# Attention over three packed key planes, batches in turn, the first batch's later layers in fixed slots of the second's attention

## The diff under test

- The loop over units is written out, and the batches come in turn: units 0 to 3 are batch 0, units 4 to 7 batch 1.
- A slot's four heads with their high and low parts (twelve blocks of 32 rows) are laid into three planes of 128 rows, for keys (`kS`) and queries (`qS`); a slot has three score matmuls. ScalarE and VectorE write each key piece once as `k_hi` and `k_lo` (128 partitions), and eight DMAs copy it into the planes; twelve DMAs copy the queries.
- Slots go head group by head group, four key tiles each; values are scaled and mixed once per quarter of a unit.
- Two value pieces of unit 0 move from the prologue into the unit; the first weight load is cut into smaller ones.
- The later layers of batch 0 are put into slots 69 to 127 beside the attention of batch 1, with weight loads of their own; those of batch 1 follow alone. The quantisation of the last weight is spread over earlier slots.

```diff
-PAIRS = TK // UK
-UNITS = B * PAIRS
+UNITS_PER_B = TK // UK
+UNITS = B * UNITS_PER_B
 SLOTS = UT * C
+ALL_SLOTS = SLOTS * UNITS
+QUARTERS = C * UNITS
 QSCALE = float(D) ** -0.5
 LN_EPS = 1e-5
...
+def plan_pieces():
+    plan = {}
+    for u in range(UNITS):
+        if u == 0:
+            plan[slot_of(0, 0, 0)] = ("V", 2, 0)
+            plan[slot_of(0, 0, 2)] = ("V", 3, 0)
+        else:
+            plan[slot_of(u, 0, 0)] = ("K", 2, u)
+            plan[slot_of(u, 1, 0)] = ("K", 3, u)
+        if u + 1 < UNITS:
+            plan[slot_of(u, 1, 0) if u == 0 else slot_of(u, 0, 2)] = ("V", 0, u + 1)
+            plan[slot_of(u, 1, 2)] = ("V", 1, u + 1)
+            plan[slot_of(u, 2, 0)] = ("K", 0, u + 1)
+            plan[slot_of(u, 2, 2)] = ("V", 2, u + 1)
+            plan[slot_of(u, 3, 0)] = ("K", 1, u + 1)
+            plan[slot_of(u, 3, 2)] = ("V", 3, u + 1)
+        if u + 2 < UNITS:
+            for c in range(C):
+                plan[slot_of(u, 2 + c // 2, 2 * (c % 2) + 1)] = ("T", c, u + 2)
+    for r, g in enumerate((33, 49, 65, 81)):
+        plan[g] = ("W", r, None)
+    return plan
+
+
...
+ROWS_OUT = 69
+CROSS = (71, 73)
+RESIDUAL = 75
+NORMALISE = 78
+NORM_T, NORM_T_OUT = 80, 81
+LQK, LQK_OUT = 83, 84
+GQK = (85, 87)
+G_SHIFT, G_EXP, G_SOFT = 89, 90, 91
+LVGV, LVGV_OUT = 93, 94
+DOTS, DOTS_MASK, DOTS_EXP, DOTS_SOFT = 96, 97, 98, 100
+GQ_T, GQ_T_OUT = 99, 100
+DOTS_T, DOTS_T_OUT = 102, 103
+KV, KV_OUT = 104, 105
+HEADS, HEADS_OUT = 107, 108
+SELF = (109, 110)
+FFN_AT = {0: 111, 1: 112, 2: 112, 3: 112, 4: 114}
+FFN_AT.update({FIRST_QUANT + n: 115 + n // 2 for n in range(QUANT_STEPS)})
+QUANT_T, QUANT_T_OUT = 122, 123
+FFN = (124, 125)
...
+        kS = sb("kS", [P, C, PLANES, UK], F32R)
+        k_hi = sb("k_hi", [P, 2, UK], F32R)
+        k_lo = sb("k_lo", [P, 2, UK], F32R)
+
+        qS = sb("qS", [P, C, PLANES, 2 * TQ], F32R)
         v = sb("v", [P, 2, UT, E])
...
+            def move_keys(m, u):
+
+                sp.wait_ge(drained, NUM["K", m, u] + 1)
+                if u:
+                    sp.wait_ge(scored, slot_of(u - 1, m, UT - 1) + 1)
+                n = K_NUM["K", m, u] % 2
+                for plane, first, rows, src in ((0, 0, slice(0, D), k_hi), (0, D, slice(0, D), k_hi),
+                                                (1, 0, slice(D, 3 * D), k_hi), (1, 2 * D, slice(D, 3 * D), k_hi),
+                                                (2, 2 * D, slice(3 * D, P), k_hi), (2, 3 * D, slice(3 * D, P), k_hi),
+                                                (0, 2 * D, slice(0, 2 * D), k_lo), (2, 0, slice(2 * D, P), k_lo)):
+                    size = rows.stop - rows.start
+                    sp.dma_start(kS[first:first + size, m, plane].bitcast(F32), src[rows, n].bitcast(F32)
+                                 ).then_inc(k_moved[m], 16)
+
+            def move_queries(b, ms, signal):
+                for plane, quadrant, head, src in ((0, 0, 0, q_hi), (0, 1, 0, q_lo), (0, 2, 0, q_hi), (0, 3, 1, q_hi),
+                                                   (1, 0, 1, q_hi), (1, 2, 1, q_lo), (1, 1, 2, q_hi), (1, 3, 2, q_lo),
+                                                   (2, 0, 2, q_hi), (2, 1, 3, q_hi), (2, 2, 3, q_hi), (2, 3, 3, q_lo)):
+                    to, rows = slice(D * quadrant, D * quadrant + D), slice(D * head, D * head + D)
+                    cols = slice((head - plane) * TQ, (head - plane + 1) * TQ)
+                    sp.dma_start(qS[to, ms, plane, cols].bitcast(F32), src[rows, b, ms].bitcast(F32)
+                                 ).then_inc(signal, 16)
+
...
+            for m in range(C):
+                move_keys(m, 0)
+            sp.wait_ge(zeroed, 1)
+            sp.wait_ge(q_lo_out, 1)
+            move_queries(0, slice(0, C), q_moved)
+            reload_raw(2)
...
+            def scale(q):
+                u, m = divmod(q, C)
+                pool.wait_ge(summed, q + 1)
                 nc.gpsimd.tensor_tensor(
-                    vn[:, t % 2].rearrange("p (h d) -> p h d", h=H), v[:, b, t].rearrange("p (h d) -> p h d", h=H),
-                    rsums[:, t % 2].unsqueeze(2).to_broadcast([P, H, D]), ALU.mult).then_inc(scaled, 1)
+                    vn[:, q % 2].rearrange("p t (j d) -> p t j d", j=HG),
+                    v[:, u % 2, :, m * P:(m + 1) * P].rearrange("p t (j d) -> p t j d", j=HG),
+                    rsums[:, q % 2].unsqueeze(3).to_broadcast([P, UT, HG, D]), ALU.mult).then_inc(scaled, 1)
+
...
+            def split_K(m, u):
+                n = K_NUM["K", m, u]
+                if n >= 2:
+                    _, m2, u2 = K_ORDER[n - 2]
+                    act.wait_ge(k_moved[m2], 16 * K_COPIES * (u2 + 1))
+                act.wait_ge(piece, NUM["K", m, u] + 1)
+                nc.scalar.activation(k_hi[:, n % 2], bank_of["K", m, u][:], ACT.Identity, bias=bk_col[:, m:m + 1]
+                                     ).then_inc(hi, 1)
 
...
+            for g in range(ALL_SLOTS):
+                q, t = divmod(g, UT)
+                act.wait_ge(maxed, g + 1)
+                if t == 0 and q >= 2:
+                    act.wait_ge(mixed, B + q - 1)
+                for j in range(HG):
+                    ins = nc.scalar.activation(ex[:, q % 2, t, j], score[t][:, j * TQ:(j + 1) * TQ], ACT.Exp,
+                                               bias=negmax[:, t, j:j + 1], accum_out=sums[:, q % 2, t, j:j + 1])
+                ins.then_inc(exped, 1)
+                kind, index, u = PLAN.get(g, (None, None, None))
+                if kind == "K":
+                    split_K(index, u)
+                if kind == "T":
+                    split_T(index, u)
...
+            def scores(g):
+                u, (m, t) = g // SLOTS, divmod(g % SLOTS, UT)
+                if g >= UT:
+                    pe.wait_ge(exped, g - UT + 1)
+                else:
+                    pe.wait_ge(drained, len(PROLOGUE))
+                if t == 0:
+                    pe.wait_ge(k_moved[m], 16 * K_COPIES * (u + 1))
+                    if g == 0:
+                        pe.wait_ge(q_moved, 16 * Q_COPIES)
+                    if u == UNITS_PER_B:
+                        pe.wait_ge(q1_moved[m], 16 * Q_COPIES)
+                k = slice(t * P, (t + 1) * P)
+                for plane in range(PLANES):
+                    ins = nc.tensor.matmul(score[t][:, plane * TQ:(plane + 2) * TQ], kS[:, m, plane, k], qS[:, m, plane],
+                                           start=plane == 0, stop=True, skip_group_check=True)
+                ins.then_inc(scored, 1)
+
+            def mix_tile(q, t):
+                b, m = q // (C * UNITS_PER_B), q % C
+                for j in range(HG):
+                    ins = nc.tensor.matmul(att[b][D * j:D * j + D, m * TQ:(m + 1) * TQ],
+                                           vn[:, q % 2, t, j * D:(j + 1) * D], ex[:, q % 2, t, j],
+                                           start=False, stop=True, skip_group_check=True)
+                return ins
+
+            def mix(q):
+                pe.wait_ge(scaled, q + 1)
+                for t in range(UT):
+                    ins = mix_tile(q, t)
                 ins.then_inc(mixed, 1)
 
...
+            halves = (range(0, C // 2), range(C // 2, C))
+            pe.wait_ge(mixed, B)
+            for g in range(ALL_SLOTS):
+                q, t = divmod(g, UT)
+                scores(g)
+                if g in PLAN:
+                    kind, index, u = PLAN[g]
+                    pe.wait_ge(drained, free_at[PLAN[g]])
+                    if kind == "K":
+                        keys(index, u)
+                    elif kind == "V":
+                        values(index, u)
+                    elif kind == "T":
+                        transposed(index, u)
+                    else:
+                        weight_rows(index)
+                if t == UT - 1 and q:
+                    mix(q - 1)
+                if g in CROSS:
+                    cross(0, halves[CROSS.index(g)])
...
+            for t in range(UT):
+                pe.wait_ge(last_scaled, t + 1)
+                ins = mix_tile(QUARTERS - 1, t)
+            ins.then_inc(mixed, 1)
+
+            cross(1, range(C))
...
+            def drain_K(m, u):
+                dve.wait_ge(hi, HI["K", m, u] + 1)
+                n = K_NUM["K", m, u] % 2
+                nc.vector.scalar_tensor_tensor(k_lo[:, n], bank_of["K", m, u][:], bk_col[:, m:m + 1],
+                                               k_hi[:, n].bitcast(F32), ALU.add, ALU.subtract).then_inc(drained, 1)
+
```

More of the change, by code:

```diff
@@ L33 @@
 ROUND = 1.5 * 2.0 ** 20
[L38 to L58, removed]
@@ L61 @@
[L61 to L74, removed]
@@ L75, with slot_of @@
[L75 to L77 removed]
+PLANES = 3
+K_COPIES = 8
+Q_COPIES = 12
+WARM_UP = 10
+def slot_of(u, m, t):
+    return SLOTS * u + C * m + t
+def plan_pieces():
[20 more added lines that the diff above has]
+    return plan
@@ new lines @@
+PLAN = plan_pieces()
```

(234 more changed lines are left out.)

856 lines of the change are left out of this document (314 added, 542 removed).

## The program it belongs to

```python
# B=2, T=128, E=512, context 2048, 16 heads of 32
q = layernorm(x) @ Wq + bq ; k, v = split(ctx @ Wkv + bkv)
scores = einsum('bhqd,bhkd->bhqk', q, k) / sqrt(32)
attn = softmax(scores, axis=2)      # over the QUERIES, so each key row is normalised by itself
x = x + einsum('bhqk,bhkd->bhqd', attn, v) @ Wo + bo
# layer 2: 4 heads of causal local attention, 12 heads of blocked linear attention, @ Wo + bo
x = x + self_attention(layernorm(x))
# layer 3: rows and weight quantised to an FP6 grid in blocks of 32
x = x + dequant(fp6(layernorm(x))) @ dequant(fp6(weight)).T + bias
```

## Baseline

| | |
|---|---|
| time | 399.89 us |
| span of the profiled execution | 396.8 us |
| TensorE busy | 370.9 us (93%) |
| VectorE busy | 264.5 us |
| ScalarE busy | 271.0 us |
| GpSimd busy | 54.4 us |
| 512 exponentials, first to last start | 53.5 to 331.4 us |
| all DMA | 20.19 MB, mean 51 GB/s |
| chain that ended last | TensorE 78%, VectorE 10%, ScalarE 5% |

### Profiler output for the unedited kernel

How to read it: one execution, slowest core, us unless ns; L and a number is a source line. 1 busy time by engine, 2 the same in 40 slices (tenths; PEclk the granted TensorE clock), 3 DMA queues, 4 the chain that set the end, 5 groups by cost and what they waited for, 6 DMA issues and landing times.

```text
span 396.8 us, 7972 instructions
## 1 busy us (share of the span) xinstructions
PE 370.9 (93%) x2771; PEld 293.8 (74%) x2771; DVE 264.5 (67%) x449; ACT 271.0 (68%) x1173; POOL 54.4 (14%) x58
## 2 busy tenths in 40 slices
PE   7679999999999999999999999999998997999946
PEld 6468788888888888888888888888886684545322
DVE  1865857778656776786676679756688562544891
ACT  2346759879888987888798889878899795231000
POOL 4350001111201211111111012111112121100310
PEclk9969999999999999999999999999999999999969
DMA  7930300011002000200110020003000830000001
GB/s 291 356 148 0 106 2 1 2 63 47 0 2 107 2 0 0 106 0 0 54 51 0 0 106 0 0 0 106 1 2 2 291 134 2 0 1 2 0 0 53
DMA packets 8116, 20.19 MB, mean 51 GB/s; under 512 B 1440, under 2 KB 1440, under 8 KB 7072
## 3 DMA queue, kind: packets, MB, share of 16 engines
q1 hardware_dynamic: 5984, 17.83, 12.6%
q10 hardware_dynamic: 2112, 2.10, 1.6%
HBM read 19.40 MB, written 0.52 MB: 50 GB/s over the span
## 4 chain that ended last, share of the span: by engine, by line
PE 78%; DVE 10%; ACT 5%; issue 4%; POOL 2%; DVEq 0%; POOLq 0%; ACTq 0%
PE score L661 8%; PE proj L584 8%; PE proj L585 7%; PE proj L586 7%; PE att L646 7%; PE proj L574 7%; PE proj L575 7%; PE proj L576 7%; PE score L662 7%; ACT ex L483 3%; PE proj L565 3%; PE score L624 2%; PE score L827 1%; PE proj L737 1%; DVE xn L849 1%
## 5 line engine op out<-in xcount | busy, mean ns | idle before, releaser
L483 ACT ACTIVATE ex<-score,negmax 128x128 f32<-128x128 f32 x512 | 181.8, 379 | 42.3 <-DVE negmax L959 41.1
L959 DVE TENSOR_REDUCE negmax<-score 128x4 f32<-128x512 f32 x128 | 87.8, 688 | 63.1 <-PE score L662 62.3
L483 ACT ACTIVATION_READ_ACCUMULATOR ex<-score,negmax 128x1 f32 x512 | 110.5, 217 | 0.0
L661 PE MATMUL score<-q_hi,kT 128*128 128x256 f32 x256 | 71.1, 303 | 0.0
L372 POOL TENSOR_TENSOR vn<-v,rsums 128x512 f32<-128x512 f32 x31 | 32.8, 1058 | 263.6 <-DVE rsums L964 263.6
L662 PE MATMUL score<-q_lo,kT 128*128 128x256 f32 x256 | 65.4, 281 | 0.0
L574 PE MATMUL proj<-ctxT_hi,wkv_hi 128*128 128x512 f32 x128 | 52.0, 406 | 3.4 <-DVE ctxT_lo L900 2.6
L435 ACT ACTIVATE kT<-proj,bk_col 64x512 fp32r<-64x512 f32 x64 | 44.0, 687 | 16.3 <-PE proj L576 10.4
L661 PEld LDWEIGHTS score<-q_hi,kT 128*128 128x128 f32 x256 | 48.2, 188 | 8.7 <-issue 6.2
L909 DVE SCALAR_TENSOR_TENSOR kT<-proj,bk_col,kT 64x512 fp32r<-64x512 f32 x64 | 48.0, 750 | 6.3 <-ACT kT L435 4.6
L575 PE MATMUL proj<-ctxT_lo,wkv_hi 128*128 128x512 f32 x128 | 51.5, 403 | 0.0
(11 more groups left out here) (172 smaller groups left out, 428.2 us busy)
## 6 DMA issues: line engine op xcount, KB each, us to landing
raw<-in_ctx SPq DMA_DIRECT2D x8, 1024.0 KB, 4.8
ex<-in_L_xattn_Wkv ACTq DMA_DIRECT2D x2, 1024.0 KB, 16.4
v<-in_L_xattn_Wq SPq DMA_DIRECT2D x1, 1024.0 KB, 11.5
fw<-in_L_ffn_weight SPq DMA_DIRECT2D x1, 1024.0 KB, 16.1
raw<-in_L_xattn_Wo SPq DMA_DIRECT2D x1, 1024.0 KB, 5.4
over_wkv<-in_L_attn_Wq SPq DMA_DIRECT2D x1, 1024.0 KB, 5.3
over_wkv<-in_L_attn_Wk SPq DMA_DIRECT2D x1, 1024.0 KB, 7.8
over_wkv<-in_L_attn_Wv SPq DMA_DIRECT2D x1, 1024.0 KB, 10.3
```

The lines of the kernel that those rows point to most:

```text
L483: ins = nc.scalar.activation(ex[:, t % 2, h], score[m][:, j * TQ:(j + 1) * TQ], ACT.Exp, bias=negmax[:, m, j:j + 1], accum_out=sums[:, t % ...
L661: nc.tensor.matmul(heads, kT[:, b, m, pair, k], q_hi[:, b, m, pair], start=True, stop=False)
L959: nc.vector.tensor_reduce(negmax[:, m], score[m][:].rearrange("p (j q) -> p j q", j=HG), AX.X, ALU.max, negate=True).then_inc(maxed, 1)
```

## Measured

Run time went up by 9.0%.

The changed kernel takes 434.57 us (median of 4 runs, 432.54 to 436.37) against 399.82 us: the ratio is 1.0899, 95% interval 1.0868 to 1.0931. It is 34.8 us slower where 385 us was predicted.

What follows compares the result with a forecast made beforehand. TensorE was taken to bound the attention. Scores, tail, added later layers, last-unit gaps and copy stall summed as 399.9 - 15 - 12.5 + 17 - 6 + 4 = 387 us; smaller early weight loads made it 385, range 376 to 394.

Steps and rivals of the forecast that it cites:

- The step on the scores: Attention: three score matmuls a slot instead of four give back 128 x 0.12 = about 15 us, all on the path.
- The step on the later layers: Attention: 17 us more of the first batch's matmuls where TensorE is full, some 6 us recovered in the last unit.
- The step on the tail: After the last mix: one batch alone needs 49 to 50 us instead of 62, 12 to 13 less.
- The step on the copies: Filling planes by DMA: keys have about 18 us of slack; first queries, moved after their split, stall TensorE 4 us.
- The way to the slower side: First batch's steps wait 1 to 2 us each, or key copies queue behind weight loads: 20 us, 405 us; slower 0.11.

## Review

### Why the prediction was wrong

**The main cause.** The prediction forecast 385 us; the change took 434.57 us against 399.82. The attention, from first score to last mix, grew from 281.1 to 322.4 us, and the tail behind it fell only from 63.7 to 57.2 us. The largest part of the growth is the first batch's later layers, put beside an attention in which TensorE already set the pace: with them left out the kernel took 412.23 us and its attention 295.4 us, 27.0 us less. Of these, 25.6 us lie in the half that holds the layers, 24.5 of them TensorE's busy time. The kernel before had 8.5 us of such matmuls in its own attention, so some 17 us of the 41.3 are layers that were added. The second part is the copying of the second batch's queries: with these copies left out too the attention took 286.3 us, 9.1 us less (9.4 us when they alone were left out). The rest, some 15 us, no run took apart. In the trace of the change it stands mainly as 14 waits, 10.2 us in all, of TensorE for a key drain, and as two value projections (5.6 us) moved into the attention, against scores that are shorter by 10 us; smaller waits make up what is left.

**The step on the scores** (three matmuls in the place of four give back 128 x 0.12 = 15 us) was right in its mechanism. In TensorE's timeline, from start to start, the scores of all slots went from 69.2 to 59.1 us, so 10 us; with the first batch's later layers left out they came to some 56 us, close to the 15 us promised. But nothing of it reached the end, because a wait had been put at nothing. A value projection now uses the bank of the key projection two before it, with only a short transpose between, and waits 0.72 us for VectorE to drain that bank, where the kernel before waits for nothing. These waits, 10.2 us, are as long as the gain. Changing places of value projection and transpose only moved the wait (0.59 us for the other drain, 436.85 us in all).

**The step on the later layers** (17 us more of matmuls in the attention, 6 of them in gaps of the last unit) had the matmuls nearly right: from start to start they take 21.7 us there instead of 8.5. The failure is the gaps. There are none to fill: the last three units, stretches of 16 score slots each, take 47.8, 41.4 and 29.5 us with the layers and 37.9, 32.7 and 21.3 us without. The last matmuls also add a wait of 4.32 us for the quantised rows, which TensorE, taking its work in order, spends ahead of the scores of the next slot.

**The step on the tail** (49 to 50 us instead of 62, by what the second batch no longer doubles) gave a tail of 57.2 us. What it had wrong is the price of the projections, 3.7 us each, three times: they took 5.37, 5.69 and 6.39 us, 6.4 us more in all and so most of the miss. TensorE, idle for 22.6 of 57.2 us, was granted 0.75 of its clock instead of 0.95. Its busy time in the tail fell by 17.1 us and the tail by 6.5 only: much of that work had run beside the other batch's chain, and the chain of one batch stayed. The change had also dropped the filler matmuls of the kernel before, which the prediction did not count. Put back alone they gave 1.7 us of tail (432.05 us in all); with the first batch's later layers and the second batch's query copies left out the same fillers went with a tail of 52.3 us instead of 58.7 (the latter with the later layers alone left out). Why the clock fell where it did stays open in part. In the run with fillers they ended 3.0 us before the quantised rows came, and the projection behind took 6.75 us; the kernel before, idle for 5.0 us at the same place, ran its projection there in 5.62 us. But the projection behind the self-attention took 5.96 us in one of the two runs with fillers and 3.70 us in the other, with the same short waits ahead of it. The Trainium skill, "TensorE: Matmul & The Clock Gate", in the part on the HAM clock gate, states that the array runs at 1.2 or 2.4 GHz depending on how busy it has recently been. The trace agrees in direction: 0.95 with 51.7 busy us in 63.7, 0.75 with 34.6 in 57.2.

**The step on the copies** (keys have 18 us of slack, one stall of 4 us ahead of the first score) counted landings and overlooked issues. The stall itself was right in size: TensorE waited 4.3 us ahead of the first score. But each issue holds SyncE's queue for 0.6 us, and the chain ahead of that moment is 44 of them in a row and a single landing of 2.07 us. The first score came at 54.3 us, 2.3 us later than before in spite of two value projections (5.6 us) less ahead of it; TensorE had also waited for VectorE twice before that, 5.4 and 3.4 us (2.6 and 2.2 us before the change). At the change of batch 48 query copies, 30 us of queue, stand between the key copies, and that unit takes 49.1 us; without them 41.4 us. The prediction had no term for this. Issued in twice the number with the same bytes, the key copies of three units cost 25.3 us more (459.85 us), and the halved copies landed no later, so it is the count. The Trainium skill, "DMA: Bandwidth & Descriptors", rules for kernel authors, says to coalesce many small transfers, since under 64 KB one pays mostly overhead. The trace agrees for the issue: a copy of 64 KB and one of half that size both take 0.6 us of the queue, and so does one of 128 KB.

**The way to the slower side** was named as waits of a dozen steps, or key copies queued behind weight loads, 20 us in all, ending at 405 us. In size the waits came: TensorE is idle for 25.6 us more in the attention than before. But that is luck for the greater part, as they are mostly others than those named. Ahead of the first batch's later matmuls 6.8 us of waits stand in the trace (4.32, 1.64 and 0.88 us), and with these layers left out TensorE was still idle for 29.6 us of the attention instead of 30.6. The others are the key drains, and the queue of copies at the change of batch, where the key copies stood behind query copies and not behind weight loads. With 25.6 us in the place of 20 the rival's sum would still end at 411 us: the gaps, the tail and the first score were off as well.

### What to carry to other kernels

Work moved from a tail into a stage where the same engine is already full costs its whole duration there, while the tail gives back only what was on its chain: compare the two before counting a gain (here some 17 us paid, 6.5 us returned). Price what stays in the tail at the clock that it may get there, not at the clock of a full stage: the same projection took 3.7 us in one and 5.4 to 6.4 us in the other. Count the issues of a DMA queue as busy time of an engine, 0.6 us each, at the densest stretch and not on the mean. When an operation is made shorter or moved, look at what used its time as cover: a drain that was hidden behind a long piece may now be waited for.

### What had not been expected of the hardware

- A DMA issue on SyncE's queue takes 0.59 to 0.64 us for 16, 32, 64 or 128 KB alike, back to back, while the landing of a copy takes about 2 us. In the kernel with doubled issues the queue set the pace of the first half of the attention, while the DMA engines were busy for a share of 0.33 there (54 to 232 us).
- Ten filler matmuls kept TensorE busy for 8.8 us at full clock (0.97 over that stretch), and the projection that began 4.4 us after the last of them ran at half clock, in 6.75 us instead of 3.7.
